# Overlapping both borders of a linear attention stage, taking a data-dependent branch before it, and a different last normalisation

## The diff under test

The first tiles of linear attention are staged, transposed and projected during the last two shift groups, and TensorE's branch is taken ahead of linear attention (its code is in both branches). The last two shift groups are normalised by ScalarE, two tiles a step, in tiles 4 to 7 of linear attention, with scales that GpSimd computes in tiles 1 and 2. The first group of the gated layer is staged, transposed and split in the last tiles of linear attention, and its first two up-projections are put ahead of the last output projection. In the last group the residual has a buffer of its own, VectorE normalises, and the store is in two halves from two queues. PSUM banks are renumbered so that the neighbours don't share them; statistics of linear attention get buffers of their own.

```diff
@@ SyncE @@
-            with sp.Fori(0, GROUPS) as g:
+            with sp.Fori(0, GROUPS - 1) as g:
...
+            sp.wait_ge(last_ready, 1)
+            sp.dma_start(out_tok[:, TILES - GT:TILES - 2, :], X[:, TILES - GT:TILES - 2, :]).then_inc(stored, 16)
@@ TensorE @@
@@ in batch3 @@
+                    if isinstance(n, int) and t == TILES - 2:
+                        pe.wait_ge(l_xT, TILES)
+                        turn_x4(0)
@@ in shift_ffn, between R2 and V2 @@
                 if ahead:
                     turn_x2(g + 2)
+                if last:
+                    project3(0)
...
+            pe.wait_ge(w4_ready, PIECES + 1)
+            pe.matmul(psum[7][:, 0:1], ones, low_sum[:], start=True, stop=True).then_inc(low_counted, 1)
             shift_ffn(GROUPS - 2, 0, ahead=False)
+            turn_x3(0, 0)
             shift_ffn(GROUPS - 1, 1, ahead=False)
+            turn_x3(1, 1)
+            project3(1)
+            turn_x3(2, 0)
             pe.wait_ge(low_known, 1)
...
-            def groups(parts):
-                turn_x4(0)
+            def stages(parts):
+                batch3(0)
+                with pe.Fori(1, BATCH - 1) as n:
+                    batch3(n)
+                batch3(BATCH - 1)
+                pe.wait_ge(l_phi, TILES)
+                pe.wait_ge(l_read, 3 * TILES)
+                up(0, 0, parts)
+                up(0, 1, parts)
                 turn_o3(TILES - 1)
                 out_project3(TILES - 1)
-                pe.wait_ge(l_phi, TILES)
-                pe.wait_ge(l_read, 3 * TILES)
-                for o in range(HC):
-                    up(0, o, parts)
+                up(0, 2, parts)
+                up(0, 3, parts)
@@ ScalarE @@
+            def norm_ffn(h, t):
+                if t == 0:
+                    act.wait_ge(f_scale, h + 1)
+                last = act.activation(tile_of(X, (GROUPS - 2 + h) * GT + t), zt[h][:, t, :], ACT.Identity,
+                                      bias=shiftg[h][:, t:t + 1], scale=rsg[h][:, t:t + 1])
+                if t == GT - 1:
+                    last.then_inc(x2_ready, 1)
@@ in batch3 @@
+                    if isinstance(n, int) and n == 0 and k >= PER_BATCH // 2:
+                        for j in range(2):
+                            norm_ffn((k - GT) // 2, (2 * k + j) % GT)
+                    if isinstance(n, int) and t == TILES - 4:
+                        act.wait_ge(x3_ready, 2 * GT)
+                        stage_x(0, g_tr, g_xg)
+                    if isinstance(n, int) and t == TILES - 2:
+                        read_x4(0)
+                    if isinstance(n, int) and t == TILES - 1:
+                        stage_x(1, g_tr, g_xg)
...
+            act.wait_ge(x2_ready, GROUPS - 4)
             stage_x3(0, 0)
             stage_x3(1, 1)
+            group2(GROUPS - 2, 0)
             act.wait_ge(l_ones, 1)
             read_x3(0)
             stage_x3(2, 0)
+            group2(GROUPS - 1, 1)
             features(0, 0)
...
+            act.wait_ge(last_ready, 2)
+            act.dma_start(out_tok[:, TILES - 2:TILES, :], X[:, TILES - 2:TILES, :]).then_inc(stored, 16)
@@ VectorE @@
@@ in batch3, ahead of finish @@
+                    if isinstance(n, int) and t == TILES - 1:
+                        low_x(0)
@@ in group2 @@
                 if ahead:
                     mix(g + 1, 1 - h)
+                else:
+                    elu(0, 0)
...
+                if not ahead:
+                    elu(1, 1)
                 statistics(z, mvp[h], GT, f_stats)
...
             def residual4(g):
+                i = int(isinstance(g, int) and g == GROUPS - 1)
                 dve.wait_ge(g_y, g + 1)
-                wait(dve, x4_ready, g)
+                wait(dve, x4_ready, g - i)
...
+            def last_norm():
+                dve.wait_ge(last_scaled, 1)
+                for t in range(GT):
+                    last = dve.tensor_scalar(tile_of(X, TILES - GT + t), zt[1][:, t, :], mvp[1][:, t, 0:1], rs[:, t:t + 1],
+                                             ALU.subtract, ALU.mult)
+                    if t % 2:
+                        last.then_inc(last_ready, 1)
...
-                    if o == 2 and there(g - 1, GROUPS):
+                    if o == (2 if ahead else 0) and there(g - 1, GROUPS):
                         residual4(g - 1)
...
+            gate(0, 0)
+            gate(0, 1)
             finish(TILES, 0)
-            dve.wait_ge(x3_ready, TILES)
-            for o in range(HC):
-                gate(0, o)
+            gate(0, 2)
+            gate(0, 3)
@@ GpSimd @@
+            def scale_ffn(h):
+                pool.wait_ge(f_stats, GROUPS - 1 + h)
+                pool.tensor_tensor(shiftg[h][:], mvp[h][:, :, 0], minus[:].to_broadcast([P, GT]), ALU.mult)
+                link(pool.tensor_tensor(rsg[h][:].unsqueeze(2), mvp[h][:, :, 1:2], eps[:].unsqueeze(2), ALU.add))
+                link(pool.tensor_tensor(rsg[h][:], rsg[h][:], half[:], ALU.pow))
+                pool.tensor_tensor(shiftg[h][:], shiftg[h][:], rsg[h][:], ALU.mult).then_inc(f_scale, 1)
@@ in batch3 @@
+                    if isinstance(n, int) and n == 0 and k in (1, 2):
+                        scale_ffn(k - 1)
...
-            steps(GROUPS)
+            pool.wait_ge(g_stats, GROUPS)
+            inverse_std(rs, mvp[1], GT, last_scaled)
```

More of the change, by code:

```diff
@@ L332, in build @@
         z3 = [st(f"z3{i}", [P, P]) for i in range(2)]
+        rsg = [st(f"rsg{i}", [P, GT]) for i in range(2)]
+        shiftg = [st(f"shiftg{i}", [P, GT]) for i in range(2)]
+        mv3 = [st(f"mv3{i}", [P, 2]) for i in range(2)]
+        st3 = st("st3", [P, 6])
         rs3 = [st(f"rs3{i}", [P, 1]) for i in range(2)]
@@ L482, in out_project, with turn_x3, project3 @@
                 pe.matmul(Y, onT[2 * i + 1][:], wos[1][:], start=False, stop=True).then_inc(y_done, 1)
+            XT, QKV, SUMS, OT, Y3 = psum[4], psum[5], (psum[6], psum[7], psum[0]), psum[2], psum[3]
+            def turn_x3(t, k):
+                pe.wait_ge(l_xg, t + 1)
+                wait(pe, l_xT, t)
+                pe.transpose(XT[:, 0:P], xg3[k % 2][:], ident).then_inc(l_tr, 1)
+            def project3(t):
+                pe.wait_ge(l_xT, t + 1)
+                wait(pe, l_phi, t)
+                pe.matmul(QKV[:, 0:3 * P], ones_b[:], b3[:, 0:3, :].rearrange("p c n -> p (c n)"), start=True, stop=False)
+                pe.matmul(QKV[:, 0:3 * P], xT3[:], wqkvT[:].rearrange("p c n -> p (c n)"),
+                          start=False, stop=True).then_inc(l_qkv, 1)
@@ new lines, in sums @@
+            def sums(k, part, matrix, start):
+                lo, hi = SPLIT[part]
+                exact, rounded = matrix
+                if part == 0:
+                    return pe.matmul(SUMS[0][:, 0:(hi - lo) * NE * HD], exact, kv[k % 4][:, lo:hi].rearrange("p h e d -> p (h e d)"),
+                                     start=start, stop=True, skip_group_check=True)
+                for kvx in (kvh, kvl):
+                    mm = pe.matmul(SUMS[part][:, 0:(hi - lo) * NE * HD], rounded[:],
+                                   kvx[k % 2][:, lo:hi].rearrange("p h e d -> p (h e d)"),
+                                   start=start and kvx is kvh, stop=True, skip_group_check=True)
+                return mm
@@ new lines, in upto, with behind, turn_o3 @@
+            def upto(t, k, part):
+                pe.wait_ge((l_kv, l_kvl, l_kvl2)[part], t + 1)
+                wait(pe, l_read, 3 * (t - 1) + part + 1)
+                sums(k, part, (upper, upper_r), start=k == 0).then_inc(l_cum, 1)
+            def behind(t, k, part):
+                pe.wait_ge(l_read, 3 * t + part + 1)
+                sums(k, part, (lower, lower_r), start=False)
+            def turn_o3(t):
+                pe.wait_ge(l_o, t + 1)
+                wait(pe, l_oTs, t)
+                pe.transpose(OT[:, 0:P], o3[:], ident).then_inc(l_oT, 1)
@@ new lines, in out_project3, with batch3 @@
+            def out_project3(t):
+                pe.wait_ge(l_oTs, t + 1)
+                wait(pe, l_yread, t)
+                pe.matmul(Y3[:, 0:P], ones_b[:], b3[:, 3, :], start=True, stop=False)
+                pe.matmul(Y3[:, 0:P], ident, tile_of(X, t), start=False, stop=False)
+                pe.matmul(Y3[:, 0:P], oT3[:], woT[:], start=False, stop=True).then_inc(l_y, 1)
+            def batch3(n):
+                for k in range(PER_BATCH):
+                    t = PER_BATCH * n + k
+                    for part in range(3):
+                        upto(t, k, part)
+                    if there(t + 2):
+                        project3(t + 2)
+                    if there(t + 3):
+                        turn_x3(t + 3, k + 1)
+                    if there(t - 1):
+                        turn_o3(t - 1)
+                    if k < PER_BATCH - 1:
+                        for part in range(3):
+                            behind(t, k, part)
+                    if there(t - 1):
+                        out_project3(t - 1)
```

(292 more changed lines are left out.)

31 lines of the change are left out of this document (11 added, 20 removed).

## The program it belongs to

```python
x = layernorm(x + window_attention(x))      # two banks of 16 heads, windows of 128, fused, own norm
x = layernorm(x + shift_ffn(x))             # sigmoid(xr Wr') * (relu(xk Wk')**2 Wv'), x mixed with x one token back
# causal linear attention, 16 heads of 8; phi(a) = elu(a) + 1
q, k, v = phi(x Wq' + bq), phi(x Wk' + bk), x Wv' + bv
num, den = q . cumsum(k v), q . cumsum(k)    # over the 1024 tokens of a batch
x = layernorm(x + (num / (den + 1e-6)) Wo' + bo)
# gated feed-forward, hidden 512, ternary weights with a scale for each output
h = silu(s1 * (x W1')) * (s2 * (x W2'))
h = gelu(sh1 * (h H1')); h = gelu(sh2 * (h H2'))
x = layernorm(x + s3 * (h W3'))
```

## Where the time went without the edit

| | before |
|---|---|
| median of 3 runs | 1444.16 us |
| profiled execution, its own time | 1443.71 us |
| its span | 1441.8 us |
| granted TensorE clock, mean | 0.987 |
| PE / DVE / ACT / POOL busy | 94% / 79% / 74% / 64% |
| POOL `kv` product (L1510), mean of 64 | 2459 ns |

### One profiled run, no edit

The page is one execution under the profiler, slowest core; times in us unless marked ns, Lnnn a source line. Parts: engine busy times, 40 slices in busy tenths (PEclk is TensorE's granted clock), DMA queues, the critical chain, the costliest instruction groups (busy, mean ns, idle before and its releaser), DMA issues.

```text
span 1441.8 us, 43249 instructions
## 1 busy us (share of the span) xinstructions
PE 1355.7 (94%) x13530; PEld 978.4 (68%) x13530; DVE 1140.6 (79%) x2839; ACT 1072.9 (74%) x2411; POOL 917.9 (64%) x1422
## 2 busy tenths in 40 slices
PE   6999999999999999998778999999988999999996
PEld 4677777777777767775545666666656888888885
DVE  5888888888888888886786999999985567667663
ACT  4999999989999999996544556565647777777774
POOL 2666666666666666665887999999963344344443
PEclk9999999999999999999997999999989999999999
DMA  3200000000000000000000000000000000000000
GB/s 93 73 15 15 11 15 11 15 14 12 15 11 15 13 13 15 11 11 2 0 0 1 1 1 0 0 0 0 0 1 1 8 15 15 7 15 15 7 15 22
DMA packets 32823, 18.02 MB, mean 13 GB/s; under 512 B 3600, under 2 KB 31376, under 8 KB 32784
## 3 DMA queue, kind: packets, MB, share of 16 engines
q1 hardware_dynamic: 31776, 17.07, 4.1%
q10 hardware_dynamic: 1008, 0.46, 0.1%
HBM read 13.33 MB, written 4.19 MB: 12 GB/s over the span
## 4 chain that ended last, share of the span: by engine, by line
PE 68%; DVE 18%; issue 4%; POOL 4%; ACT 2%; POOLq 2%; DVEq 1%; DMA 0%; ACTq 0%
PE bank L667 22%; PE bank L431 9%; PE bank L461 9%; DVE bank L1286 6%; PE bank L418 5%; DVE prod L1277 5%; PE bank L468 3%; PE bank L440 3%; DVE kvl L1267 3%; PE bank L449 3%; PE bank L404 2%; PE bank L406 2%; PE bank L405 2%; PE bank L481 2%; POOL rs L1394 2%
## 5 line engine op out<-in xcount | busy, mean ns | idle before, releaser
L1100 DVE TENSOR_REDUCE m<-bank 128x4 f32<-128x512 f32 x512 | 329.0, 684 | 62.6 <-PE bank L418 60.9
L798 ACT ACTIVATE probs<-bank 128x1024 f32<-128x1024 f32 x256 | 248.3, 1024 | 24.8 <-PE bank L449 24.8
L1423 POOL TENSOR_TENSOR kx<-kT,cst 128x512 fp32r<-128x512 f32 x128 | 133.1, 1039 | 127.8 <-ACT kT L774 115.1
L1546 POOL TENSOR_TENSOR hal<-gated,hah 128x512 fp32r<-128x512 f32 x64 | 82.2, 1295 | 178.2 <-ACT hah L983 178.0
L780 ACT ACTIVATE qx<-bank,bqs,cst 128x128 f32<-128x128 f32 x512 | 191.9, 462 | 0.0
L418 PE MATMUL bank<-kx,qr 32*128 32x512 f32 x512 | 167.9, 637 | 5.2 <-DVE m L1100 1.3
L1510 POOL TENSOR_TENSOR kv<-va,phi 128x1152 f32<-128x1152 f32 x64 | 157.4, 2459 | 8.2 <-DVE phi L1260 8.2
L992 ACT ACTIVATE hid<-bank,scol 128x512 f32<-128x512 f32 x128 | 88.4, 690 | 86.4 <-PE bank L667 86.2
L431 PE MATMUL bank<-qx,kT 32*128 32x512 f32 x1024 | 148.0, 643 | 0.0
L461 PE MATMUL bank<-probs,vz 128*32 128x128 f32 x4096 | 138.4, 276 | 5.9 <-DVE on L1115 1.9
L461 PEld LDWEIGHTS bank<-probs,vz 128*32 128x32 f32 x4096 | 104.3, 109 | 39.8 <-issue 21.2
(11 more groups left out here) (199 smaller groups left out, 3754.9 us busy)
## 6 DMA issues: line engine op xcount, KB each, us to landing
xTw<-in_xT SPq DMA_DIRECT2D x64, 64.0 KB, 1.8
X<-in_x SPq DMA_DIRECT2D x64, 64.0 KB, 1.8
out_y<-X SPq DMA_DIRECT2D x16, 256.0 KB, 2.3
w<-in_h1T SPq DMA_DIRECT2D x1, 1024.0 KB, 7.8
w<-in_h2T SPq DMA_DIRECT2D x1, 1024.0 KB, 11.7
cst<-in_cst SPq DMA_DIRECT2D x1, 392.0 KB, 3.6
w<-in_w3T SPq DMA_DIRECT2D x1, 256.0 KB, 2.8
w<-in_w1T SPq DMA_DIRECT2D x1, 256.0 KB, 3.3
```

Source lines behind the costliest of these rows:

```text
L798: act.activation(probs[b][:, 2 * half:2 * half + 2].rearrange("p g j q -> p (g j q)"), S[:, half * 1024:(half + 1) * 1024], ACT.Exp).then_ ...
L1100: dve.tensor_reduce(m32[b][:, g, 0:J], M[:, g % 2 * 512:(g % 2 + 1) * 512].rearrange("p (j k) -> p j k", k=P), AX.X, ALU.max, negate=True) ...
L1423: pool.tensor_tensor(kx[r][:], kT[r][:].unsqueeze(1).to_broadcast([P, J, P]), cst[:, C_MK:C_MK + J].unsqueeze(2).to_broadcast([P, J, P]), ...
```

## Measured

New time over old: 0.9885, so faster.

The changed kernel takes 1428.3 us (median of 4 runs, 1426.08 to 1428.54) against 1444.43 us for the kernel before beside it: 16.1 us less, a ratio of 0.9885 with a 95% interval of 0.9868 to 0.9903.

A forecast was written before the change was run, and what follows sets the result against it. Three places one after another on the chain that ends last were taken to bound the kernel, so gains add: first border 6, second border 6, end 3.5, sum 15.5, giving 1428.7 us, range 1423 to 1436.

The forecast's parts named there:

- First border: Start of linear attention after the feed-forward groups: starting tiles 0 and 1 from groups long normalised saves 6 us net.
- First border, the start: Start of linear attention: phi of tile 0 waits for its projection and comes at about 751.5, 11 us earlier.
- the deduction of 2 us: First border: last group's combine, statistics and second phi still precede the first tile on VectorE; 2 us taken off.
- 2.5 us for the scales on GpSimd: First border: two sets of scales, about 1.9 us each, on an already full GpSimd; 2.5 us taken off.
- 0.5 for ScalarE's normalisations: First border: eight normalisations moved to ScalarE; 0.5 us taken off.
- Second border: Linear attention to gated layer: first gate follows the last quotient, at about 1077 instead of 1083.51; 6 us saved.
- The branch: Second border: 1.31 us of issue at TensorE's branch on the chain, passed beforehand; part of that border's 6 us.
- Last group: Kernel end: second buffer removes group 15's wait (about 2 us), VectorE replaces GpSimd passes, smaller store; 3.5 us saved.
- The other side: GpSimd falls behind in attention, or TensorE's branch loop issues later (19 us over 64 tiles): 1448 us; slower 0.04.

## Review

### Why the prediction was right in its sum, and where its terms were off

The kernel takes 1428.3 us; 1428.7 was forecast, with 0.92 for faster. The main cause is the one that was put first: linear attention no longer waits until GpSimd has normalised the whole layer before it. With that border alone put back the kernel took 1437.45 us and saved only 5.9 us of the 16.1 against the kernel before on the same chip. Its first long reduce (the VectorE reduce that each attention tile has) stood at 773.76 us, as before the change (773.67), and not at 760.71. So 9 to 10 us of the saving is this border, about 3 the last group, and about 2.4 the second border. The sum of the forecast was right partly by luck, because its errors cancelled: the first border was put too low and the other two too high.

- First border, the start (forecast: the first phi waits for its projection and comes 11 us earlier, at about 751.5). The wait was the right one, but the projection of tile 0 was done by 748.23, sooner than forecast. VectorE made this phi at 748.94, while it waited for group 13. That is 13.7 us earlier than before, of which 1.06 was there ahead of the border.
- First border, the deduction of 2 us for the last group's combine (the step that adds the layer's input), statistics and second phi. Mis-sized: from the first phi to the first long reduce it was 11.0 us before (762.62 to 773.67) and is 11.8 after, so 0.7 was lost. Most of that work fits into time in which VectorE waited before. The combine did become slower, 2.10 us beside a GpSimd product against 0.69, but a later step that was held up in the same way before (`kvl`, 2.21 us) took 1.49.
- First border, 2.5 us for the scales on GpSimd and 0.5 for ScalarE's normalisations. The first is right: the distances of the long reduces grew from 4.74 to 5.90 and 6.12 us in the two tiles with GpSimd's scale steps, and with these steps left out five reduces took 18.6 us and not 21.3. The second is nothing that shows: the tiles with those passes keep 4.7 to 4.8 us. Together the border was forecast at 6 us and gave 9 to 10.
- Second border (forecast 6 us: the first gate follows the last quotient). The mechanism is right: the first gate began 2.8 us after the start of the last long reduce, where it was 10.8 before, and the last low part of the first gated group ended 5.8 us sooner after it (12.9 against 18.7). The step that failed is to take such an advance for a gain in time. The low part of x stands ahead of that reduce now (0.7 us). And in the profiled execution TensorE's lower clock, which before lay ahead of the dense matmuls, fell on the first of them: 34 took 10.87 us and not 8.19, so 2.7 went back. In five profiled executions with this early work and no filler matmuls they took 10.87, 9.87, 9.26, 9.23 and 8.17 us. With the second border alone put back the kernel took 1431.66 us against 1429.24 beside it, so the overlap is worth about 2.4 us.
- The branch (1.31 us of issue, counted within that term). With the branch in front and everything else at that border as before, the same distance was 17.8 us and not 18.7, so about 0.9 us was saved.
- Last group (forecast 3.5 us). With it alone put back the kernel took 1430.74 us, 2.4 more, and the trace shows 2.9 us. The wait for the normalisation of the group before was put at 2 us: the residual stood 6.6 us behind the last matmul of the second hidden layer before and 5.4 after, so it was 1.2. A reason lies in the trace: GpSimd's last pass of the group before now runs beside the last low part on VectorE, which took 1.46 us and not 0.69. The rest, VectorE's four passes (1.12 us together) in place of two on GpSimd (1.04 each), and two half stores in place of a whole one, gave 1.8.
- The other side (GpSimd falls behind for good, or TensorE issues later in the branch: 1448 us). Neither came: from tile 4 on the tile distance is 4.7 to 4.8 us as before.

### What to carry to other kernels

At a border between stages, ask which tiles the next stage needs first: here only the first groups, normalised long before, while the wait was for the last. What is deferred has to go to an engine with room: eight passes on ScalarE (4 to 6 tenths busy) were free, while 3.4 us of small steps on GpSimd (9 tenths busy in that stage) cost 2.5 to 2.7. And work brought forward on TensorE is worth only what the dense stretch behind it keeps: look at the granted clock there, in more than one execution, before counting the gain.

### What the runs showed of the hardware that was not expected

VectorE and GpSimd hold each other up when a VectorE operation has both inputs in SBUF, and in these rows the one that starts first keeps its time. The combine `zt<-zt,X` of 128x512 took 2.10 us at 750.55: it started within a GpSimd product that ran from 749.93 to 752.11, and ended 0.54 us behind it. The last low part started at 1415.66 within a GpSimd pass that ended at 1416.57, and ended 0.55 us behind it (1.46 us). Both took 0.69 us in the groups before. Where VectorE starts first it is the other way round:

```profile
737.58 0.69 DVE L1267 SCALAR_TENSOR_TENSOR zt<-zt,X 128x512 f32<-128x512 f32 x1 [0.15 <-DVE zt L1264]
737.77 1.40 POOL L1467 TENSOR_TENSOR zt<-zt,mvp 128x512 f32<-128x512 f32 x1
```

Here the combine kept 0.69, and GpSimd's pass took 1.40 where it takes 1.04 with VectorE idle (1430.79 in the trace before). A VectorE operation with one input in PSUM wasn't held up: `prod<-bank,phi` started at 755.67 within a GpSimd step that ran from 755.32 on, and took 0.59 us, the mean of all 64 (599 ns). The Trainium skill says in GPSIMD Engine Reference, Key points, that GpSimd shares its SBUF interfaces with VectorE and that instructions with two SBUF inputs are among those that contend; this trace agrees, with 2.10 against 0.69 us.

TensorE's clock isn't fixed by the program alone. In two executions of the changed kernel TensorE was busy 2.23 and 2.08 of the 4 us from 1072 to 1076; in the first the granted clock then was 0.50 from 1076 to 1080, in the second it stayed at 1.00, and the first lost 2.7 us in the stage behind. The Trainium skill, in TensorE: Matmul & The Clock Gate, Part 1, names two levels, 1.2 and 2.4 GHz, set by how busy TensorE has been; the rows agree on the levels (0.50 and 1.00; in the stretch at 0.74 the 512-column matmuls go from 0.63 to 0.39 us at about 1082), and no run here shows what decided between these two executions.
